# Fewer row gathers in the routing block, and 18 unread products on TensorE between the counts and the inverse products

**Profile.** The page is one execution under the profiler, slowest core; times in us unless marked ns, Lnnn a source line. Parts: engine busy times, 40 slices in busy tenths (PEclk is TensorE's granted clock), DMA queues, the critical chain, the costliest instruction groups (busy, mean ns, idle before and its releaser), DMA issues. The chain is left out here.

```text
span 613.6 us, 11678 instructions
## 1 busy us (share of the span) xinstructions
PE 548.2 (89%) x3564; PEld 486.4 (79%) x3564; DVE 455.8 (74%) x925; ACT 351.6 (57%) x719; POOL 263.7 (43%) x289
## 2 busy tenths in 40 slices
PE   4779999994999999999999999888459999999993
PEld 3669999983788888888888888665348989999992
DVE  4788988874438888888888898489945766785572
ACT  3368888752148877878877887126322623663251
POOL 4145554760024444534434444114347763683311
PEclk9789999997899999999999999899559999999998
DMA  8245422200522232222232200541427571661100
GB/s 257 53 113 148 126 77 51 53 1 1 130 52 53 68 73 68 53 52 52 70 73 66 52 1 1 191 191 35 151 66 258 180 282 34 230 241 44 43 21 2
DMA packets 25802, 57.00 MB, mean 93 GB/s; under 512 B 5640, under 2 KB 10377, under 8 KB 23704
## 3 DMA queue, kind: packets, MB, share of 16 engines
q1 hardware_dynamic: 22248, 49.19, 27.4%
q0 software_dynamic: 2256, 5.55, 3.2%
q10 hardware_dynamic: 1248, 1.66, 0.9%
HBM read 33.28 MB, written 4.87 MB: 62 GB/s over the span
## 5 line engine op out<-in xcount | busy, mean ns | idle before, releaser
L990 POOL TENSOR_SCALAR h_p<-h_p,h_rs 128x1024 f32<-128x1024 f32 x64 | 72.2, 1128 | 117.3 <-DVE h_rs L1084 117.2
L1094 DVE TENSOR_REDUCE h_nmx<-h_psS 128x1 f32<-128x1024 f32 x64 | 77.9, 1217 | 14.2 <-PE h_psS L1173 13.8
L1071 DVE TENSOR_TENSOR h_pTl<-h_psT,h_pTh 128x512 fp32r<-128x512 f32 x128 | 81.6, 678 | 9.2 <-ACT h_pTh L1014 9.2
L1014 ACT CAST h_pTh<-h_psT 128x512 fp32r<-128x512 f32 x128 | 69.2, 589 | 31.9 <-PE h_psT L1131 31.9
L1038 ACT ACTIVATE h_p<-h_psS,h_nmx 128x1024 f32<-128x1024 f32 x64 | 72.2, 1128 | 14.4 <-DVE h_nmx L1094 14.4
L1142 PE MATMUL h_psO<-h_pTh,h_vs 128*128 128x256 f32 x256 | 68.6, 301 | 2.9 <-DVE oT L1079 2.2
L1131 PE MATMUL h_psT<-ident,h_p 128*128 128x128 f32 x512 | 67.5, 273 | 1.3 <-DVE h_pTl L1071 1.2
L1131 PEld LDWEIGHTS h_psT<-ident,h_p 128*128 128x128 f32 x512 | 59.3, 141 | 10.9 <-issue 2.7
L1142 PE MATMUL h_psO<-h_pTl,h_vs 128*128 128x256 f32 x256 | 63.6, 281 | 0.0
L382 POOL TENSOR_TENSOR a_p<-a_p,a_rs 128x616 f32<-128x616 f32 x32 | 38.9, 1217 | 53.7 <-DVE a_rs L488 53.7
L1142 PEld LDWEIGHTS h_psO<-h_pTh,h_vs 128*128 128x128 f32 x256 | 48.3, 189 | 6.7 <-issue 5.4
(11 more groups left out here) (329 smaller groups left out, 1385.6 us busy)
## 6 DMA issues: line engine op xcount, KB each, us to landing
wst<-in_m_w SPq DMA_DIRECT2D x16, 1024.0 KB, 7.0
bias<-in_m_b SPq DMA_DIRECT2D x8, 640.0 KB, 6.8
h_kl<-h_lo SPq DMA_DIRECT2D x32, 128.0 KB, 2.4
h_kh<-h_hi SPq DMA_DIRECT2D x30, 128.0 KB, 2.4
fw<-in_f_w SPq DMA_DIRECT2D x8, 384.0 KB, 4.0
rows<-x_all SPq DMA_DIRECT2D x4, 518.0 KB, 3.7
a_qs<-a_qhi SPq DMA_DIRECT2D x16, 128.0 KB, 2.4
a_qf<-a_qhi SPq DMA_DIRECT2D x16, 128.0 KB, 2.4
```

The source lines that it names most:

```text
L990: pool.tensor_scalar(pr[:, u % 4], pr[:, u % 4], rs[:, u:u + 1], 0.0, ALU.mult, ALU.add).then_inc(pn_ready, 1)
L1014: act.copy(pTh[u // QP % 2][:, hf * HK:(hf + 1) * HK, u % QP * P:(u % QP + 1) * P], psT[hf][:]).then_inc(pT_hi, 1)
L1071: vec.tensor_tensor(pTl[u // QP % 2][part], psT[hf][:], pTh[u // QP % 2][part], ALU.subtract).then_inc(pT_lo, 1)
L1094: vec.tensor_reduce(nmx[:, u:u + 1], psS[u % 2][:], AX.X, ALU.max, negate=True).then_inc(max_ready, 1)
```

**Timings so far.**

- time, median of 3 runs: 615.55 us (615.48 to 621.21)
- profiled execution: 615.31 us, span 613.6 us
- mean granted clock of TensorE: 0.949
- busy: PE, PEld, DVE, ACT, POOL: 89%, 79%, 74%, 57%, 43%
- granted clock, 434 to 461 us: 0.50
- granted clock, 464 to 520 us: 1.00

**Computes.**

```python
logits = jnp.einsum('bsh,he->bse', x, w_router)      # x here: layernorm of the stream
probs = jax.nn.softmax(logits, axis=-1)
sel = jnp.argmax(probs, axis=-1)
wgt = jnp.take_along_axis(probs, sel[..., None], axis=-1)[..., 0]
for e in range(n_experts):
    h = jax.nn.relu(xt @ w1[e] + b1[e])
    y = h @ w2[e] + b2[e]
    m = (sel_t == e).astype(xt.dtype) * wgt_t
    out = out + m[:, None] * y
```

**Change tried.** GpSimd issues one gather in the routing block in place of three; gathers 1 to 3 are issued at the start of the experts, behind the first arrival. TensorE runs 18 fp32r products of 512 columns, whose results nobody reads, between the counts and the wait for the inverse products; they take the weights `w1h0`, the first expert's high part, and wait until its first half is there. TensorE loads one loop end ahead of the experts' first transpose and two behind it, where it loaded two and one.

```diff
@@ context_mlp, gpsimd
             pool.wait_ge(src_ready, 1)
-            for g in range(3):
-                gather(pool, t, g)
+            gather(pool, t, 0)
@@ context_mlp, tensor
             ins.then_inc(count_ps, 1)
+            pe.wait_ge(t["high1"], 1)
+            for _ in range(18):
+                pe.matmul(psX[:, 0], t["w1h0"][:, 0:P], t["w1h0"][:, 0:CW], start=True, stop=True)
             pe.wait_ge(sent_ready, 1)
@@ experts, gpsimd
-            for g in range(3, NG):
+            arrived(pool, t, 0)
+            for g in range(1, 4):
+                gather(pool, t, g)
+            for g in range(4, NG):
                 arrived(pool, t, g - 3)
                 gather(pool, t, g)
                 if 4 <= g < 6:
@@ experts, tensor
                 if e == 0:
+                    bounds(1)
+                    transpose_x(0)
                     bounds(2)
-                    transpose_x(0)
-                    bounds(1)
                 pe.wait_ge(low1, 2 * (e + 1))
```

**After the run.** New time over old: 0.9964, so close to no change.

The changed kernel takes 613.8 us in the median of 20 executions (610.44 to 617.81), the kernel before 615.76 us (613.2 to 621.21). The ratio is 0.9964 with a 95% interval of 0.9946 to 0.9982: 2.2 us faster, 1.1 to 3.3 (the two medians lie 2.0 us apart). The profiled execution took 614.23 us, its span is 612.5 us.

A forecast was written before the change was run, and what follows sets the result against it. The prediction took a serial chain to bound the kernel where the change acts: product, src, gather, close of the routing block. Its terms, 2.8 + 0.5 - 0.4 = 2.9 us gained, gave 612.6 us, range 609.8 to 614.8.

The forecast's parts named there:

- The main cause: Close of the routing block: GpSimd closes it only when its gathers have landed; with one gather the experts start about 2.8 us earlier.
- The way to slower: Block close: fixed 2.7 us after VectorE's 451.49, half-clock products push everything by about 1.0 us, giving 616.7 us; no own chance.
- The register load: Ahead of the experts' first transpose: one TensorE register load fewer gains 0.5 us.
- ScalarE's wait for the moved gathers: Second tile's rows come later, though the first tile has 12 products meanwhile; ScalarE's waiting costs 0.4 us.
- The products: 18 products before the inverse products fit PE's idle 6.76 us: 6.2 us if the clock rises, 7.7 all at half clock.
- A clock that stays up: First 12 hidden products of the experts: expected still slow; a clock that stays up would give 2 us more.
- Carried to the end: Experts to the kernel's end: the summed 2.9 us gain is kept because PE is nearly gapless in the experts.

**Why the prediction was right, and where its steps missed.**

The forecast was 612.6 us, a gain of 2.9 us and less than 1%; measured were 613.8 us and a gain of 2.2 us (1.1 to 3.3).

**The main cause.** The routing block closed only when its last gather had landed. With three gathers the experts started 3.62 us behind the start of VectorE's last instruction of the block, with one 0.53 us: 3.09 us, where 2.8 were forecast. With three, the last gather landed at 454.4, 2.9 us behind the end of VectorE's last instruction, and the experts started 0.5 us later. With one, it landed at 451.7, ahead of the end of VectorE's last instruction (452.05), and the experts started 0.35 us behind that. The moved gathers do this by themselves: with them alone the step was 0.53 us in two executions, and the kernel took 614.05 us beside 615.52 (ratio 0.997, 0.9941 to 0.9999; a first timing of the same kernel, 0.9992, could not be told from no gain). With the products alone the step stayed 3.63 us and the ratio was 1.0004. That GpSimd's own work does not set the end was shown by two more GpSimd instructions behind the one gather: the block closed 0.71 us after the last of them, and the step stayed 0.53 us.

**How near the number came.** That is in part luck. At the second tile the gain was 3.45 us, more than the 2.9 forecast, and behind it a loss came that the forecast did not count, so that 2.2 us were left.

**The way to slower.** The rival was a close that costs a fixed 2.7 us behind VectorE's last instruction, with products at half clock that delay everything by 1.0 us, giving 616.7 us. Its terms add up to less: 451.49 + 2.7 is 454.19, 0.74 us ahead of the 454.93 of the kernel before, which makes about 615.8 us with the delay. Neither term came: with one gather the experts started 0.35 us behind VectorE's last instruction, and the clock rose under the products.

**The register load.** One register load of TensorE fewer ahead of the first transposes was put at 0.5 us. The first hidden products start 0.42 us earlier with the new order (3.32 instead of 3.74 us behind VectorE's last share instruction). At the second tile 0.06 to 0.35 us of it are left. No timing could show a step of that size.

**ScalarE's wait for the moved gathers.** It was put at 0.4 us. ScalarE did wait for the second tile's rows, 2.08 us, but off the path: it starts to normalise them at 456.43, while TensorE works on the first tile until 460.4. The second tile's hidden products start 3.45 us earlier than before, the first tile's 3.52, so at most 0.07 us of the 0.4 came.

**The products.** They were to fit, and did: 5.68 us, ahead of the inverse products. The clock rose under them to 1.00 and was down again in the stretch from 446 us, so the share products took 3.61 us as before and the first hidden products 5.21. The inverse products became 1.2 us faster, and nothing came of it, since the row numbers wait for VectorE's own run of instructions. Without the products the changed kernel took 614.0 us beside 615.52, ratio 0.997 (0.9944 to 0.9996).

**A clock that stays up.** This was said to be worth 2 us more, and it brought nothing. With 19 more unread products the clock held through the first hidden products, which took 3.05 us instead of 5.21, but the second tile's started 0.6 us later, counted from the experts' first instruction, and the ratio was 0.9962 against the 0.9964 of the change. TensorE stood for 1.56 us ahead of the transposes with no wait that the profile names, where the program has five register loads; that these fill the gap is not shown.

**Carried to the end.** This step failed: TensorE was called nearly gapless in the experts, and the gap that the trace of the kernel before does show, 1.31 us at the change to expert 2, was not counted. Between the two profiled executions 3.47 us are still there at the transposes behind that gap (37.28 us behind VectorE's last share instruction, 40.75 before), but only 1.87 at the end of the twelve hidden products after them, and 1.81 at the last product.

Two things act there. The first is that VectorE's split of the second weights stands still while GpSimd splits first weights: in the changed kernel with VectorE's split at expert 2 cut to two instructions of 16 columns, the first of them took 4.73 us, as long as GpSimd's two instructions beside it (4.74), and the second 0.16. The Trainium skill says in SBUF — State Buffer, section "Who interferes with whom", that a VectorE instruction with two SBUF inputs contends with a GpSimd instruction that reads SBUF, and that the port pair they share is an exclusive lock. The trace agrees that one engine holds the other up; those 4.73 us span two instructions of GpSimd, not one.

Moving the gathers changed how the two engines meet. GpSimd, which now issues the moved gathers ahead of its split work, gains less than the others. Counted from VectorE's last share instruction, GpSimd's pair at expert 2 starts 0.84 us earlier than before (32.23 us, 33.07 before), VectorE's 3.73 us earlier (32.05, 35.78 before), so in the profiled execution of the change they start together, where VectorE came 2.71 us behind before. But that does not settle TensorE's wait: with the moved gathers alone VectorE came 2.81 and 2.66 us behind GpSimd's start, and TensorE still waited 1.93 and 2.30 us, with 2.93 and 1.84 us of the gain left at the transposes behind that wait. The wait is 1.57 us with the change and 1.58 without its products; it is 1.31 and 1.52 with three gathers.

The second is the clock. Behind the wait the granted clock falls to half in most of the traced executions: with the change, the next twelve products took 4.52 us instead of 2.91, 1.6 us more. It did not fall in the traced execution of the kernel before, so between these two it is the clock that takes the 1.6 us. From VectorE's share instruction to the last product, with the clock up in both, it is 153.22 us before and 149.82 in the changed kernel without products, 3.40 less. With the clock down in both, it is 155.16 with the products alone and 151.41 with the change, 3.75 less; with the moved gathers alone it is 151.75 and 152.62, 3.41 and 2.54 less. So most of the gain of the second tile can reach the last product, but not all of it in every execution. Behind the last product the changed kernel takes 0.2 us more to the end (9.2 us, 9.0 before).

What stays open: why the median keeps 2.2 us and not 3.5. A longer wait and more frequent clock falls at expert 2 would do it, but one trace of each kernel can't count them. The mean granted clock, which is on record for single executions, fits with it. The changed kernel's four executions with the highest one, 0.960, took 610.4 to 611.4 us (median 610.7), its four with the lowest, 0.951, 616.3 to 617.8 (617.1). Of 75 executions of the kernel before, timed beside the experiments, the 16 with the highest, 0.952, took 613.5 to 615.9 us (614.0), the 22 at 0.945 or less 616.6 to 620.4 (618.0). So the gap is 3.3 us between the medians of the two highest groups and 0.9 between those of the two lowest; where the clock fell in them is not known. With VectorE's work at expert 2 cut to 16 columns in both kernels the difference of the medians was 3.1 us, with intervals that hold 2.2 too.

**What to carry to other kernels.**

A gather issued at the end of a block costs its landing, not its issue, if the block's close waits for it: keep what the next block needs first and move the rest behind the close. This pays until another engine's work comes last. Work that is moved still takes its engine's time; look at which other engine's instruction it will then meet. Before buying clock for a stretch, look at what else stands in the same place, here, by the program, register loads of the same engine.

**What was not expected of the hardware.**

A VectorE instruction of 128 x 16 elements took 4.73 us because GpSimd's two instructions on 128 x 1024 were running, and the next one of the same size, behind them, took 0.16; where VectorE came late in GpSimd's pair the two took 1.05 and 0.16 us. And TensorE's waits at expert 2, much alike, were followed by the full clock in two executions (1.31 and 1.58 us) and by half clock in two others (1.52 and 1.57 us), as in all with a longer one (1.78 to 4.00 us).
